# Weight scales of a cross-attention loop: sums of squares on ScalarE, TensorE and GpSimd, and two raw-weight buffers

## The chip, the cores and the metric

One Trainium2 chip, all 8 cores, one launch. Each core works on its own batch element and the cores never talk to each other. The metric is the device time in microseconds of the slowest core.

## The reference

Four residual blocks, run on x of shape (8, 256, 256) with a context of (8, 1601, 256). The first block is what matters here (cut; `hidden_states` is the layer norm of x, `cond` the context, and the block's result is added to x):

```python
...
q  = _ln(_fp8_linear_pertensor(ln_out, wq, wq_scale, q_in_scale))     # 16 heads of 128
k  = _ln(_fp8_linear_pertensor(ln_out, wk, wk_scale, k_in_scale))     # 8 groups of 128
v  = _fp8_linear_pertensor(ln_out, wv, wv_scale, v_in_scale)
core = _gqa(q, k, v)                                                  # self part, 256 keys
qx = _ln(_fp8_linear_pertensor(ln_out, wqx, wqx_scale, qx_in_scale))
kx, vx = split(einsum('bsi,oi->bso', cond, w_kv_x))                   # 1601 context tokens
xout = _gqa(qx, _ln(kx), vx)
catq = _div_clamp_fp8(concat([core, xout]), proj_smooth)
return einsum('bsi,oi->bso', catq, wproj) * (proj_in_scale * proj_w_scale)
```

The weights come in as fp32. The kernel keeps each as a pair of fp16 tensors (high part and remainder), multiplied beforehand by a scale that keeps them inside fp16's range. That scale need not be exact: it is divided out again when the products are read from PSUM. Three more blocks follow (a low-rank feed-forward, a linear attention and a ternary feed-forward with top-k); the change does not touch what they compute.

## The kernel before

Every queue is written out by hand, with a wait on a semaphore wherever one engine needs another. After a prologue (context scaled to fp16, linear-attention keys, first weights) comes a main loop over 8 groups G of heads. A group has 5 units r = 0 to 4: r = 0 is the self part (four score blocks of 256), r = 1 to 4 are the cross part (128 queries against 1601 keys each). `U = 5 G + r` counts the units.

In unit U each engine runs, in this order of its own queue:

- TensorE: `scores(U)` (into pS, once `s_free` tells that ScalarE has read the scores before), then transposes (`turn`) of the probabilities of unit U-1, products with the values (`outputs`), and "items": products and transposes that make the next group's queries, keys and values. The transposes of unit r = 0 wait on `p_ready` from VectorE.
- VectorE: `maxima(U)` (row maximum of the scores, L1229 and L1231), `take_turned` (a PSUM copy), `quantise`, then at r = 0 `package_scales(G + 2)`, at r = 4 `block_maxima(G + 3)` and `across()`, at r = 0, 1, 2 a third each of `split_weights(G + 2)` (high part and remainder), `probabilities(U)` (reciprocal, at r = 0 also the multiplication of xp and `p_ready`), statistics for the layer norms, `accumulate`.
- ScalarE: items read out of PSUM, `exps(U)` (waits on `max_ready`, gives `s_free`), copies of turned tiles. Items 10 to 16 turn queries and keys into fp16: each is staged by ScalarE (L590, L562) and its remainder is made by GpSimd (`low_part`, L429).
- GpSimd: `normalise` (L417 to L422), `low_part`, `round_outputs` (L436, L438). At r = 4 it runs the low parts of items 11, 13 and 14 and then two `round_outputs`; at r = 0 the low parts of items 15 and 16. `scores` of r = 1 wait for all seven low parts of the group.

A weight package p is 2048 columns for queries, keys and values (WMAIN) and, from p = 2, 1024 columns of projection weights (WPROJ) of group p - 2. There are 10; p = 8 and 9 hold projection weights alone. They land in one buffer `wraw`, so SyncE loads package p only after `w_made` has reached p, that is after package p - 1 has been split (r = 2 of a group). `block_maxima` takes the maximum of |w| per block of 128 columns, and `across` takes it over the 128 partitions (13 small VectorE instructions). `scales` clamps it, divides by 2^14 and takes the reciprocal.

## Time and profile before

| | before |
|---|---|
| median of 3 runs | 673.26 us (672.77 to 687.97) |
| profiled execution, device time | 671.18 us |
| its span, slowest core (core 4) | 669.4 us |
| spans of the 8 cores | 664.0 to 669.4 us |
| mean granted TensorE clock, 8 cores | 0.950 to 0.964 |
| busy: TensorE, VectorE, ScalarE, GpSimd | 82%, 76%, 53%, 45% |
| chain that ended last, by engine | VectorE 29%, TensorE 22%, issue 17%, GpSimd 3%, ScalarE 3% |
| raw weight loads (wg, wp) | 1024 KB in 6.1 us, 512 KB in 6.9 us |

Times are microseconds from the start of core 4's span. In a timeline row come the start, the length, the engine, the line of the kernel, the operation, what it writes and reads, how many instructions are merged into it, and in brackets how long the engine sat idle before it and which instruction ended that. A median above the profiled time is ordinary spread between executions.

### The profile page before, as it was taken

The numbers are of one execution on the slowest core, as the hardware profiler recorded it, in microseconds if no ns is written. First come the engines' busy times: TensorE is split into PE (matmuls) and PEld (weight loads), VectorE is DVE, ScalarE is ACT, GpSimd is POOL, SyncE is SP. The second block draws the span as 40 slices with busy tenths as digits, with TensorE's granted clock in tenths as the row PEclk, the third lists the DMA queues.
The fourth block names the chain that finished last, engine by engine and source line by source line (L and its number), as shares of the span: only waits on it lengthen the run. The fifth ranks groups of instructions, "written<-read, shape, count | busy, mean of one in ns | idle before, by whom it ended". The sixth has DMA issues, their size and how long they took to land.

```text
span 669.4 us, 10590 instructions; the slowest of 8 cores (664.0 to 669.4 us)
## 1 busy us (share of the span) xinstructions
PE 547.9 (82%) x3378; PEld 403.0 (60%) x3378; DVE 506.7 (76%) x1342; ACT 355.5 (53%) x676; POOL 301.6 (45%) x371
## 2 busy tenths in 40 slices
PE   0769999788789889889889888998988977887534
PEld 0327777556667677667668666686776764532122
DVE  4884774689988987997997998887685826579566
ACT  1451344356745754755664684584685375435520
POOL 2040044408716725734744662674571725444450
PEclk9977999799989989999999999999997989989959
DMA  7001001002002001100200200100253000000000
GB/s 205 21 0 64 1 23 72 1 1 96 1 1 94 1 1 50 47 1 1 94 1 1 95 1 1 32 1 1 67 195 126 0 1 1 0 1 1 0 0 16
DMA packets 5751, 22.15 MB, mean 33 GB/s; under 512 B 1216, under 2 KB 2368, under 8 KB 4288
## 3 DMA queue, kind: packets, MB, share of 16 engines
q1 hardware_dynamic: 5312, 21.41, 9.7%
q8 instruction: 27, 0.44, 0.3%
q14 instruction: 28, 0.23, 0.1%
q10 hardware_dynamic: 384, 0.07, 0.1%
HBM read 21.21 MB, written 0.26 MB: 32 GB/s over the span
## 4 chain that ended last, share of the span: by engine, by line
DVE 29%; PE 22%; issue 17%; DVEq 10%; POOLq 10%; POOL 3%; ACT 3%; DMA 2%; ACTq 2%; SPq 0%
PE pM L783 6%; PE pS L783 5%; DVEq L1232 4%; PE pS L985 3%; PE pO L783 3%; PE pT L970 3%; DVE wblk L1162 3%; DVE fm L1112 2%; DMA stage<-w_small 2%; DVE bnst_k L1218 2%; DVE w16m L1207 2%; DVE diag L1112 2%; ACTq L609 2%; PE pT L877 2%; ACT xp L606 2%
## 5 line engine op out<-in xcount | busy, mean ns | idle before, releaser
L783 PE MATMUL pO<-pT_cross,v 128*128 128x256 f32 (+3 forms) x442 | 97.2, 373 | 0.0
L783 PEld LDWEIGHTS pO<-pT_cross,v 128*128 128x128 f32 (+1 forms) x442 | 80.0, 197 | 8.7
L562 ACT ACTIVATE nat<-pM,gsp 128x256 f32<-128x256 f32 x82 | 36.3, 462 | 89.2 <-PE pM L783 87.4
L877 PE MATMUL pT<-ident,xp 128*128 128x128 f32 (+1 forms) x480 | 67.9, 282 | 15.2 <-DVE xp L1112 9.7
L783 PE MATMUL pS<-kx,qk 128*128 128x512 f16 (+1 forms) x384 | 72.3, 339 | 5.3 <-POOL kx L429 4.5
L606 ACT ACTIVATE xp<-pS,nmx,expscale 128x1601 f32<-128x1601 f32 x32 | 54.0, 1688 | 31.3 <-DVE nmx L1112 31.3
L877 PEld LDWEIGHTS pT<-ident,xp 128*128 128x128 f32 (+1 forms) x480 | 56.0, 144 | 19.6 <-DVE xp L1112 11.4
L1231 DVE TENSOR_REDUCE mx<-pS 128x1 f32<-128x1601 f32 x32 | 58.1, 1815 | 8.2 <-PE pS L783 8.1
L927 PE MATMUL pS<-bd_sb,ident 128*128 128x512 f32 x88 | 46.9, 664 | 18.9 <-DVEq L1539 10.2
L783 PEld LDWEIGHTS pS<-kx,qk 128*128 128x128 f16 x384 | 35.5, 99 | 43.0 <-POOL kx L429 5.3
L783 PE MATMUL pM<-w16m,ctx_space 128*128 128x256 f16 (+1 forms) x456 | 56.8, 273 | 0.5
L436 POOL TENSOR_TENSOR fsum<-fbf,fm 128x256 f32<-128x256 bf16 x32 | 22.5, 702 | 67.0 <-DVE fm L1113 65.7
L562 ACT ACTIVATE pT_cross<-pT 128x512 f32<-128x512 f32 (+1 forms) x96 | 43.4, 486 | 8.3 <-PE pT L877 2.8
L783 PEld LDWEIGHTS pM<-w16m,ctx_space 128*128 128x128 f16 (+1 forms) x456 | 43.1, 99 | 6.5 <-ACT v L562 1.4
L422 POOL TENSOR_TENSOR nat<-nat,rstd_n 128x1280 f32<-128x1280 f32 (+2 forms) x24 | 44.1, 1838 | 3.7 <-issue 0.4
L417 POOL TENSOR_TENSOR vare_n<-mv_q,eps_col 128x10 f32<-128x10 f32 x8 | 1.7, 210 | 95.0 <-DVE mv_q L1221 95.0
L927 PEld LDWEIGHTS pS<-bd_sb,ident 128*128 128x128 f32 x88 | 16.9, 209 | 45.5 <-DVEq L1539 20.6
L419 POOL TENSOR_TENSOR rstd_n<-vare_n,half_col 128x10 f32<-128x10 f32 (+2 forms) x24 | 38.5, 1605 | 3.4
L761 ACT ACTIVATE pT_cross<-xp,bound 128x1024 bf16<-128x1024 f32 x23 | 26.4, 1148 | 24.8 <-POOLq L471 19.7
L429 POOL TENSOR_TENSOR qk<-stage,qk 128x512 f16<-128x512 f32 (+1 forms) x24 | 24.0, 999 | 32.5 <-ACTq L594 32.5
L429 POOL TENSOR_TENSOR kx<-stage,kx 128x512 f16<-128x512 f32 (+1 forms) x32 | 31.2, 986 | 14.8 <-ACTq L594 13.7
L970 PE MATMUL pT<-bd_sb,xp 128*128 128x512 f32 (+1 forms) x52 | 28.4, 673 | 4.0 <-ACT pT_cross L695 3.5
(256 smaller groups left out, 1235.7 us busy)
## 6 DMA issues: line engine op xcount, KB each, us to landing
wraw<-wg SPq DMA_DIRECT2D x8, 1024.0 KB, 6.1
wraw<-wp SPq DMA_DIRECT2D x8, 512.0 KB, 6.9
nat<-factors SPq DMA_DIRECT2D x1, 2048.0 KB, 8.8
nat<-ctx_t SPq DMA_DIRECT2D x2, 800.5 KB, 9.0
w16m<-wsyn SPq DMA_DIRECT2D x1, 1024.0 KB, 6.4
w16m<-wout SPq DMA_DIRECT2D x1, 1024.0 KB, 9.2
stage<-w_small SPq DMA_DIRECT2D x1, 512.0 KB, 15.0
wraw<-w_small SPq DMA_DIRECT2D x2, 256.0 KB, 10.7
```

Of the source, the lines that this page charges most:

```text
L419: pool.tensor_tensor(rstd_n[:, 0:n], vare_n[:, 0:n], half_col[:, 0:n], ALU.pow)
L422: pool.tensor_tensor(rows_, rows_, rstd_n[:, 0:n].unsqueeze(2).to_broadcast([P, n, D]), ALU.mult).then_inc(norm_ready, 1)
L429: pool.tensor_tensor(o[1], stage[:, k % 2, 0:w], o[0], ALU.subtract).then_inc(lo_made, 1)
L562: return act.activation(o, i, ACT.Copy, scale=scale)
L606: i = act.activation(xp[:, b, 0:T], pS_all[:, 0:T], ACT.Exp, bias=nmx[:, b, 0:1], scale=expscale[:, 1:2], accum_out=rsum[:, b, 0:1])
L783: i = pe.matmul(o, a, b, start=first and n == 0, stop=last and n == len(pairs) - 1, skip_group_check=lax)
L877: i = pe.transpose(pT[c % 2][0:m, (t - lo) * P:(t - lo) * P + P], xp[:, b, at:at + m], ident[:])
L927: pe.matmul(pS[:, 3, :] if bank is None else bank, ident[:], bd_sb[:, 1, :], start=True, stop=True)
L970: pe.matmul(pT[o][0:m, :], lkT[:, o, t * P:t * P + m], bd_sb[:, 1, :], start=True, stop=True).then_inc(t_full[o], 1)
L1112: return dve.tensor_scalar(o, i, s1, None, op0)
L1231: dve.tensor_reduce(mx[:, b, 0:1], pS_all[:, 0:T], AX.X, ALU.max)
L1232: dve.drain()
```

## The change

The raw weights get two buffers, so package p is loaded once package p - 2 has been split. For packages 3 to 9 VectorE's `block_maxima` and `across` in the loop are dropped. ScalarE sums the squares of the package instead: at r = 1, behind its last item, over 1536 columns; at r = 2 over 512 and over 1024 (for packages 8 and 9 the 1024 alone). TensorE adds the three sums over the partitions by a product with ones, behind `scores` of r = 0. VectorE clamps what stands in PSUM, GpSimd takes the root by `pow` at the head of unit r = 0, and `package_scales` divides by 2^14 and takes the reciprocal. Packages 0, 1 and 2 keep the maxima. Some small tensors move: `fac_sb` into the second raw buffer, `fraw` onto `xn`, `fsum` onto `xT_space`; ScalarE's squares are dumped onto `b_syn_rows`, which is loaded later. The diff, without the lines of declarations and of these moves:

```diff
         wturn, wquad = sb("wturn", [P, 32]), sb("wquad", [32, 4])
         wall, wrow = sb("wall", [32, 1]), sb("wrow", [32, 32])
         wtop = sb("wtop", [P, 3])
+        max_in, wsquares, wroot = sb("max_in", [P, 1]), sb("wsquares", [P, 3]), sb("wroot", [P, 3])
+        wdump = b_syn_rows[:].bitcast(BF16)
         winv = sb("winv", [P, 3])
         rec = sb("rec", [P, 2, 3])
         comb = sb("comb", [P, 2, KC * 6])
...
         def finished_at(U, late):
             return [(g, h) for g, h, part, after in outputs_at(U) if part not in (HALF[0], TILE[0]) and after == late]
 
+        def raw_loads(p):
+
+            return sum((q < NG) + (q >= 2) for q in range(p % 2, p + 1, 2))
+
         def weight_parts(j, p):
 
             parts = []
             if p < NG:
-                raw_, w_ = [a.rearrange("p (k n) -> p k n", k=KC) for a in (wraw[:, 0:WMAIN], w16m[j][:, 0, :])]
+                raw_, w_ = [a.rearrange("p (k n) -> p k n", k=KC) for a in (wraw[j][:, 0:WMAIN], w16m[j][:, 0, :])]
                 wl_ = w16m[j][:, 1, :].rearrange("p (k n) -> p k n", k=KC)
                 for k in range(KC):
                     for c in range(4):
...
                 lo, hi = SEG[4]
                 parts.append((raw_[:, :, lo:hi], rec[:, j, 1:2], w_[:, :, lo:hi], wl_[:, :, lo:hi]))
             if p >= 2:
-                parts.append((wraw[:, WMAIN:], rec[:, j, 2:3], w16p[j][:, 0, :], w16p[j][:, 1, :]))
+                parts.append((wraw[j][:, WMAIN:], rec[:, j, 2:3], w16p[j][:, 0, :], w16p[j][:, 1, :]))
             return parts
 
         block = es.enter_context(nc.Block())
...
         def _(sp_):
             def load_package(p):
 
-                if p:
-                    sp_.wait_ge(w_made, p)
+                if p >= 2:
+                    sp_.wait_ge(w_made, p - 1)
                 if p < NG:
-                    sp_.dma_start(wraw[:, 0:WMAIN], wg[p]).then_inc(raw_in, 16)
+                    sp_.dma_start(wraw[p % 2][:, 0:WMAIN], wg[p]).then_inc(raw_in[p % 2], 16)
                 if p >= 2:
-                    sp_.dma_start(wraw[:, WMAIN:], wp[p - 2]).then_inc(raw_in, 16)
+                    sp_.dma_start(wraw[p % 2][:, WMAIN:], wp[p - 2]).then_inc(raw_in[p % 2], 16)
 
             for dst, src in [(xres[:, 0, :, :], x.rearrange("(s p) h -> p s h", p=P)), (colv[:], cols), (ident[:], ident_in)]:
                 sp_.dma_start(dst, src).then_inc(early_in, 16)
...
                 G, r = divmod(U, UNITS)
                 more = G + 1 < NG
                 outputs_done = finished_at(U - 1, 0) + finished_at(U - 1, 1) if U else []
+                if r == 0 and 1 <= G < NG:
+                    pool.wait_ge(wtop_ready, G)
+                    pool.tensor_tensor(wroot[:], wtop[:], root_col[:], ALU.pow).then_inc(wroot_ready, 1)
                 if r != 4:
                     for _ in outputs_done:
                         round_outputs()
...
                     act.drain().then_inc(staged, 1)
                 if n in LAST_OF_BATCH:
                     act.drain().then_inc(nat_in, 1)
+
+            def weight_squares(p, cols):
+
+                act.wait_ge(raw_in[p % 2], 16 * raw_loads(p))
+                main = wraw[p % 2][:, 0:WMAIN].rearrange("p (k n) -> p k n", k=KC)
+                for c in cols:
+                    if c < 2 and p < NG:
+                        part = [main[:, :, 0:6 * D], main[:, :, 6 * D:8 * D]][c]
+                        lo, hi = [(0, 6 * KC * D), (WPROJ, KC * 6 * D)][c]
+                        act.activation(wdump[:, lo:hi].rearrange("p (k n) -> p k n", k=KC), part, ACT.Square,
+                                       scale=max_in[:, 0:1] if c == 0 else 1.0, accum_out=wsquares[:, c:c + 1])
+                    if c == 2:
+                        act.activation(wdump[:, 0:WPROJ], wraw[p % 2][:, WMAIN:], ACT.Square, accum_out=wsquares[:, 2:3])
+                i = act.drain()
+                if 2 in cols:
+                    i.then_inc(squares_ready, 1)
 
             def exps(U):
                 u, b = U % UNITS, U % 2
...
                     take_turned(U - 1, 1)
                 for n, g in items_at(U, 3):
                     item(n, g, 3)
+                if r in (1, 2) and G + 3 < PACKAGES:
+                    weight_squares(G + 3, [[0], [1, 2]][r - 1])
                 if G == NG - 1 and r == 1:
 
                     act.wait_ge(syn_in, 16 * 2)
...
                     v = u - 1
                     for c in range(4):
                         w = min(512, T - 512 * c)
+                        if c == 2 and u == 1 and G > 0:
+                            pe.wait_ge(wtop_ready, G)
                         if c == 3:
 
                             pe.wait_ge(x_free, seen.n[id(x_free)])
                         i = product(pS[:, c, 0:w], three([qk16[:, j, a, 2 * S + v * P:2 * S + v * P + P] for a in range(2)],
                                                          [kx16[:, j, a, 512 * c:512 * c + w] for a in range(2)]))
                 i.then_inc(sc_full, 1)
+                if u == 0 and G > 0:
+
+                    pe.wait_ge(squares_ready, G)
+                    pe.matmul(pS[:, 2, 0:3], ones[:], wsquares[:], start=True, stop=True).then_inc(squares_full, 1)
 
             def turn(U, which):
...
             def block_maxima(p, k):
 
-                dve.wait_ge(raw_in, 16 * raw_loads(p))
+                dve.wait_ge(raw_in[p % 2], 16 * raw_loads(p))
                 lo, hi = (0 if p < NG else WMAIN) // D, (WMAIN if p < 2 else WMAIN + WPROJ) // D
-                dve.tensor_reduce(wblk[:, lo:hi], wraw[:, lo * D:hi * D].rearrange("p (b n) -> p b n", n=D), AX.X, ALU.max,
+                dve.tensor_reduce(wblk[:, lo:hi], wraw[p % 2][:, lo * D:hi * D].rearrange("p (b n) -> p b n", n=D), AX.X, ALU.max,
                                   apply_absolute_value=True)
                 dve.drain()
                 if p < NG:
...
                 if p >= 2:
                     dve.tensor_reduce(wmax[:, k % 4, 2:3], wblk[:, WMAIN // D:], AX.X, ALU.max)
 
-            def raw_loads(p):
-
-                return sum((q < NG) + (q >= 2) for q in range(p + 1))
-
             def package_scales(p, k):
                 j = p % 2
-                scales(k, 3, TOP, winv[:], rec[:, j, :])
+                if p < 3:
+                    scales(k, 3, TOP, winv[:], rec[:, j, :])
+                else:
+
+                    dve.wait_ge(wroot_ready, p - 2)
+                    ts(winv[:], wroot[:], 1.0 / TOP, ALU.mult)
+                    dve.drain()
+                    dve.reciprocal(rec[:, j, :], winv[:])
+                    dve.drain()
                 if p < NG:
                     ts(comb[:, j, :], col["in_blocks"], rec[:, j, 0:1], ALU.mult)
                     ts(gsp[:, j, 0:3], colv[:, S_AT:S_AT + 3], winv[:, 0:1], ALU.mult)
...
                     i = dve.scalar_tensor_tensor(out=ctx16[:, 1, k, lo:hi], in0=full_ctx[:, k * T + lo:k * T + hi], scalar=cinv[:, 1:2],
                                                  in1=ctx16[:, 0, k, lo:hi], op0=ALU.mult, op1=ALU.subtract)
                 i.then_inc(ctx_ready, 1)
+            dve.tensor_reduce(max_in[:], col["in_blocks"], AX.X, ALU.max, apply_absolute_value=True)
             dve.reciprocal(inv_smooth[:], col["smooth"])
             dve.tensor_tensor(out_scale[:], col["s_in"], col["s_p"], ALU.mult)
             dve.drain()
...
                 turns = 0 < U <= STEPS
                 if U < STEPS:
                     maxima(U)
+                if r == 0 and 1 <= G < NG:
+                    dve.wait_ge(squares_full, G)
+                    ts(wtop[:], pS[:, 2, 0:3], TINY, ALU.max).then_inc(wtop_ready, 1)
                 if turns:
                     take_turned(U - 1, 0)
                 quantise(U, 0)
                 if r == 0 and G < NG:
                     package_scales(G + 2, G + 5)
-                if r == 4 and G + 3 < PACKAGES:
-                    block_maxima(G + 3, G + 6)
-                    across()
                 if r == 0 and G < NG:
                     split_weights(G + 2, 0)
                 if U == 2:
```

## Rows read from the trace of the kernel before

**Rows 1.** Windows: length; busy PE, PEld, DVE, ACT, POOL; clock; DMA share; GB/s

```profile
329.40:383.08 53.68, 47.31 (x340) 37.61 (x338) 47.50 (x138) 33.01 (x67) 28.39 (x27) 1.00 0.09 31
...
242.00:246.00 4.00, 2.56 (x19) 2.50 (x20) 3.68 (x11) 1.03 (x3) 1.13 (x2) 0.72 0.00 0
```

**Rows 2.** Timeline of VectorE, group 3's unit r = 4 to r = 1

```profile
329.40 1.82 DVE L1231 TENSOR_REDUCE mx<-pS 128x1 f32<-128x1601 f32 x1
...
332.03 3.34 DVE L1162 TENSOR_REDUCE wblk<-wraw 128x24 f32<-128x3072 f32 x1
...
339.22 0.17 DVE L1240 RECIPROCAL rinv<-rsum 128x1 f32<-128x1 f32 x1
...
340.93 1.21 DVE L1229 TENSOR_REDUCE mx<-pS 128x4 f32<-128x1024 f32 x1
...
343.32 0.17 DVE L1112 TENSOR_SCALAR winv<-wtop 128x3 f32<-128x3 f32 x1
...
352.10 1.82 DVE L1231 TENSOR_REDUCE mx<-pS 128x1 f32<-128x1601 f32 x1
```

**Rows 3.** Timeline of ScalarE, the same stretch and two units more

```profile
331.55 1.69 ACT L606 ACTIVATE xp<-pS,nmx,expscale 128x1601 f32<-128x1601 f32 x1 [1.50 <-DVE nmx L1112]
...
338.25 0.63 ACT L562 ACTIVATE kx<-stage 128x512 f16<-128x512 f32 x1
...
360.94 0.47 ACT L562 ACTIVATE nat<-pM,gsp 128x256 f32<-128x256 f32 x1 [2.60 <-PE pM L783]
...
373.25 0.47 ACT L562 ACTIVATE nat<-pM,gsp 128x256 f32<-128x256 f32 x1 [2.60 <-PE pM L783]
```

**Rows 4.** Timeline of TensorE, the same stretch

```profile
336.62 1.47 PE L783 MATMUL pS<-qk 128*128 128x256 f16 x12
...
341.06 0.33 PE L832 MATMUL pM<-ident,nat 128*128 128x128 f32 x1 [1.25 <-DVE xres L1287]
...
350.98 1.09 PE L877 MATMUL pT<-ident,xp 128*128 128x128 f32 x8 [1.79 <-DVE xp L1112]
```

**Rows 5.** Timeline of GpSimd, the same stretch

```profile
338.98 1.16 POOL L429 TENSOR_TENSOR kx<-stage,kx 128x512 f16<-128x512 f32 x1 [1.07 <-ACTq L594]
...
342.54 0.67 POOL L438 TENSOR_TENSOR catT<-fsum,fm 128x256 f16<-128x256 f32 x1
...
343.37 1.54 POOL L429 TENSOR_TENSOR kx<-stage,kx 128x512 f16<-128x512 f32 x2 [0.16 <-issue]
```

**Rows 6.** Groups by form: count | busy us, mean ns | idle us before

```profile
L409 POOL TENSOR_TENSOR rstd<-vare,half_col 128x1 f32<-128x1 f32 x8 | 4.5, 558 | 1.1
...
L419 POOL TENSOR_TENSOR rstd_n<-vare_n,half_col 128x5 f32<-128x5 f32 x8 | 9.4, 1172 | 1.1
...
L734 ACT ACTIVATE kx<-w16m 128x2048 bf16<-128x2048 f32 x2 | 3.8, 1910 | 0.2
...
L734 ACT ACTIVATION_READ_ACCUMULATOR kx<-w16m 128x1 f32 x2 | 0.4, 186 | 0.0
...
L1032 PE MATMUL pM<-absum,ones 128*128 128x2 f32 x2 | 0.3, 216 | 0.0
```

**Rows 7.** Timeline of VectorE, units r = 0 of groups 1 and 6

```profile
181.55 0.17 DVE L1112 TENSOR_SCALAR winv<-wtop 128x3 f32<-128x3 f32 x1
...
448.26 0.17 DVE L1112 TENSOR_SCALAR winv<-wtop 128x3 f32<-128x3 f32 x1
...
456.12 1.83 DVE L1231 TENSOR_REDUCE mx<-pS 128x1 f32<-128x1601 f32 x1 [0.63 <-PE pS L783]
```

**Rows 8.** Timeline of GpSimd, the same two units

```profile
181.59 0.67 POOL L438 TENSOR_TENSOR catT<-fsum,fm 128x256 f16<-128x256 f32 x1
...
447.44 0.68 POOL L436 TENSOR_TENSOR fsum<-fbf,fm 128x256 f32<-128x256 bf16 x1
```

**Rows 9.** Timeline of the prologue, ScalarE and TensorE

```profile
14.48 1.28 ACT L661 ACT_TABLE_LOAD   x1 [14.48 <-PE pT L793]
...
19.65 8.22 PE L927 MATMUL pS<-bd_sb,ident 128*128 128x512 f32 x12 [5.26 <-DMA bd_sb<-wf]
```

29 lines of the change are left out of this document (16 added, 13 removed).

## The prediction, made before the changed kernel was run

> **What bounds the kernel now.** I read the page first (spans and clocks of the cores, busy shares, the chain that ended last), then one period of the main loop by windows, then that period engine by engine in the timelines, and last the same units in the first and last groups. The page is an average over stages; the windows are of more use. One period, from the maxima of r = 4 in group 3 to those in group 4, is 53.68 us, and in it VectorE is busy for 47.50 us, TensorE for 47.31, ScalarE for 33.01 and GpSimd for 28.39 [rows 1]. VectorE and TensorE are equally full, so a period can't lose what VectorE loses unless TensorE and the queues between them follow. VectorE's own timeline shows two parts of the period. At r = 4 it does the maxima of the scores, then `block_maxima` and `across`, which fill it from 332.03 to 339.22, 7.2 us; then it reaches the maxima of r = 0 at 340.93, the package scales at 343.32 and the maxima of r = 1 at 352.10 [rows 2].
>
> The reader should see that the 7.2 us lie in a place where the others aren't waiting for VectorE. The exponentials of r = 4 start at 331.55, before the block maxima begin, and from there ScalarE stages items 11, 13 and 14 back to back until 338.25 + 0.63 = 338.88 [rows 3]. GpSimd makes the last low part from 338.98 to 340.14 [rows 5]. Then come two `round_outputs`, four instructions, to 342.54 + 0.67 = 343.21, and the low parts of items 15 and 16 from 343.37 [rows 5]. TensorE has the scores of r = 0 done at 336.62 + 1.47 = 338.09 [rows 4], 2.8 us before VectorE looks at them. So two things follow r = 4's maxima: VectorE's chain, and a chain ScalarE, GpSimd that ends at 343.21. Today VectorE arrives at the scales at 343.32, as good as together with it.
>
> **What is removed.** 7.2 us of VectorE in each of five periods (packages 3 to 7); in two later ones the reduction covers 1,024 columns in place of 3,072. The clamp stays, at another place. Worth of it in VectorE's queue: up to 5 x 7.2 = 36 us. What it gains at once: the maxima of r = 0 may start at 338.1, and `accumulate` comes earlier, so TensorE's 1.25 us wait for it [rows 4] goes. Neither ends a chain: the exponentials of r = 0 stand behind ScalarE's staging, and p_ready stands behind VectorE's scales and splits.
>
> **What is added, step by step.**
>
> *GpSimd's root and its place.* `pow` on one column takes 0.56 us and on five 1.17 us [rows 6]; a line through both gives (1.17 - 0.56) / 4 = 0.15 a column and 0.86 for three, with 0.56 and 1.17 as the ends. It is the first instruction of unit r = 0 in GpSimd's queue, so it stands behind the two `round_outputs` of r = 4. It can't start before 343.21 + 0.16 = 343.37 and ends at 344.23. VectorE is at that point early: it clamps at about 339.7, copies a turned tile and then waits some 3 us for the root. `package_scales` then starts its multiplication at 344.27 where it was at 343.32 [rows 2]: 0.95 us later. Behind the waiting VectorE are the scales, the first third of the split, the probabilities of r = 0 (for which TensorE already waits 1.79 us [rows 4]), `quantise` and the maxima of r = 1. All of them shift by 0.95, and from r = 1 on the exponentials wait for the maxima as before (1.50 us at r = 4 [rows 3] is one such wait), so nothing takes the shift up again. Groups 2 to 5: 4 x 0.95 = 3.8 us; ends 4 x 0.65 = 2.6 and 4 x 1.26 = 5.0.
>
> *Group 1* has no `accumulate` at r = 4 and VectorE was earlier: its scales started at 181.55 [rows 7], while GpSimd's rounds end at 181.59 + 0.67 = 182.26 [rows 8]. Root from 182.42 to 183.28, scales at 183.32: 1.8 us later.
>
> *Groups 6 and 7* (packages 8 and 9, little to scale and to split). In group 6 the scales started at 448.26 [rows 7]. The rounds begin at 447.44 [rows 8] and take 343.21 - 340.14 = 3.07 us where VectorE leaves them alone [rows 5], so the root is there at 447.44 + 3.07 + 0.16 + 0.86 = 451.53, 3.3 us later. Of that the wait of 0.63 us ahead of the maxima at 456.12 [rows 7] takes a part, and so does the slack behind the exponentials. I take 1.4 us, between 0 and 3.3. In group 7, with nothing left to scale after it, I expect TensorE's own work to hide the same shift and take 0, again between 0 and 3.3.
>
> The Trainium skill ("SBUF — State Buffer", on the shared port pair) says that a VectorE instruction in a two-port mode and a GpSimd instruction exclude each other for their whole length. By that rule group 6's split, which now meets the low parts of items 15 and 16 and not the rounds, would be held until they end, and the sum would be about 0.7 us higher. The trace agrees with the rule in so far as the rounds are stretched there.
>
> *The low parts of items 15 and 16* move behind the root: 343.37 + 0.86 + 1.54 = 345.8. The scores of r = 1 wait on them, but these are then complete by 348.2, 5 us before VectorE's maxima at 353.0. Cost 0.
>
> *ScalarE's squares.* 2,048 columns with a sum take 1.91 us and reading the sum 0.19 [rows 6]; 512 columns take 0.63 and 1,601 take 1.69 [rows 3]. So 1,536 columns take about 1.6 and 1,024 about 1.1: 1.8 us at the end of r = 1, and 0.63 + 1.1 + 2 x 0.19 = 2.1 us at the end of r = 2. The first stands where ScalarE sits idle for 2.60 us before 360.94, the second where it sits idle for 2.60 us before 373.25 [rows 3], both waiting for TensorE. Cost 0, with 0.5 us of cover left; without cover each microsecond goes straight into r = 2 and r = 3.
>
> *TensorE's product* with ones: two passes of 0.22 us [rows 6], behind the scores of r = 0 and ahead of item 15, which waits for a staging buffer there anyway. Cost 0 (at most 0.4). The wait on `wtop_ready` at r = 1 is long over.
>
> *The loads.* Package p comes a period earlier, in the same quiet places. Only package 1 is new at the start: 1,024 KB behind everything else. The small loads of `wf` from the other queue, for which TensorE waits 5.26 us until 19.65 [rows 9], share the engines with it. At the first slice's 205 GB/s that is 5 us at worst and 0 if it stays behind; I take 0.2, as it is issued last. One more small reduction in the prologue is in that.
>
> *TensorE's clock.* VectorE's delay lengthens TensorE's wait before p_ready from 1.79 to about 2.9 us. In group 2, in the same place, the granted clock of a 4 us stretch was 0.72 [rows 1]: 56% of it at half speed, 1.1 us of work lost; group 4 stayed at 1.00. I expect the half-speed stretches in groups 3 to 6 too. TensorE has slack there, so I take 0.3 of the 1.1 us each: 1.2 us (0 to 4.4).
>
> **Sum:** 3.8 + 1.8 + 1.4 + 0 + 0.2 + 1.2 = 8.4 us. The profiled execution took 671.18 (span 669.4 and 1.8 around it) and becomes 679.6; the median of the runs is 2.1 above it, 673.26, and becomes 681.7, in round numbers 681.5. Slightly slower, within 2%.
>
> **The rivals.**
>
> *A, the forecast:* the root is bound by GpSimd's queue. 0.73.
>
> *B, the root is not the last to come.* If GpSimd reached `pow` before 341, or it counted for less than its queue shows, the scales would start when VectorE is ready, at 341.0, 2.3 us earlier than now. In groups 2 to 5 that is 9.2 us, with some 1.6 in group 1 by the same reckoning 11 us: 662. Against it stand the 343.21 [rows 5] and the order of the queue. It decides for a gain as soon as the root lands before 343.3. 0.10.
>
> *E, the whole 7.2 us comes through,* because staging and rounds move with VectorE in a way that I don't see: 673 - 36 = 637. Against it: the exponentials of r = 4 start before the removed work [rows 3]. 0.05.
>
> *C, the clock.* The longer waits bring half speed in every group and its full loss of 1.1 us, or longer stretches, on the path: 3.2 us and more on top, 685 to 689. For it speaks group 2. 0.09.
>
> *D, a table switch.* The trace has one table load of 1.28 us, at 14.48 [rows 9], for all functions used so far. Should Square need another table, each batch of squares is bracketed by two loads, 2.6 us: 1.8 + 2.6 - 2.6 and 2.1 + 2.6 - 2.6, 3.9 us a group, 27 us in seven: about 708. 0.03, as exponentials, copies, ReLU, signs and magnitudes share one table. The Trainium skill ("ScalarE: Activation LUTs", table sets) warns that a function outside the active set costs a switch of about 2.7 us, and says that the cheap functions sit in every set; by the first the result would be the 708, by the second nothing.
>
> **How the numbers follow.** About 2% is what a measurement of this kernel can tell from no change: below 659.8 is faster, above 686.7 slower. Faster: E and a little of B, 0.06. Slower: D, the upper half of C and a tail of A, 0.10. The same: 0.84. The range of 669 to 689 holds A with its bounds (root, group 6, clock) and C; outside remain B, E and D with 0.18.
>
> **What would show it.** Right: in the timeline of VectorE an idle time of about 3 us ahead of `winv` in groups 2 to 5, ended by GpSimd's `wroot`; the root right behind `catT`, 0.86 us long; the period at r = 4 some 1 us longer than 53.68; ScalarE's squares inside the former 2.60 us gaps; VectorE's busy time lower by 40 us. Wrong: no idle time ahead of `winv`; a root that starts before the second `catT` ends; idle time of TensorE at items 4 and 8 ended by ScalarE (squares too long); table loads in the loop; or a period below 53.

## The result and the profile after

| | before | after |
|---|---|---|
| median of the runs on one chip | 674.23 us (4 runs) | 686.85 us (4 runs) |
| ratio, 95% interval | | 1.0214 (1.0165 to 1.0264) |
| span of core 4 in the profiled execution | 669.4 us | 681.4 us |
| VectorE busy on core 4, instructions | 506.7 us, 1342 | 468.8 us, 1237 |

The changed kernel is slower by about 2%, 12.6 us in the medians, where 8.4 were forecast. In each of its four executions the slowest cores were two with a lower mean granted clock (0.873 to 0.908), 1.8 to 7.7 us slower than the slowest core above 0.92, so here and in all runs below I read the parts from cores above 0.92, and a set in which nearly all executions had such cores gave no ratio. In the profiled one these are cores 6 and 7; cores 0 to 3 have 0.909 to 0.915. Two lines of the core list, then core 4's lines on busy time and on the chain that ended last:

```profile
core 4: 681.4 us, clock 0.940
...
core 6: 692.0 us, clock 0.873
```

```profile
PE 557.5 (82%) x3392; PEld 412.4 (61%) x3392; DVE 468.8 (69%) x1237; ACT 372.5 (55%) x710; POOL 305.7 (45%) x379
...
PE 27%; DVE 20%; issue 20%; POOLq 12%; DVEq 6%; ACT 6%; POOL 6%; ACTq 1%; DMA 1%; SPq 0%
```

VectorE lost 38 us of work, and its share of the chain went from 29% to 20%; TensorE's went from 22% to 27% and GpSimd's own from 3% to 6%. The same unit as in [rows 2], now in the changed kernel (VectorE's timeline of core 4: start, length, engine, line, operation, what it writes and reads, idle time before it and what ended that):

```profile
329.99 1.82 DVE L1271 TENSOR_REDUCE mx<-pS 128x1 f32<-128x1601 f32 x1
...
333.98 0.16 DVE L1280 RECIPROCAL rinv<-rsum 128x1 f32<-128x1 f32 x1 [1.28 <-ACTq L637]
...
336.97 0.88 DVE L1327 SCALAR_TENSOR_TENSOR xres<-pM,proj_scale,xres 128x256 f32<-128x256 f32 x2 [2.07 <-PE pM L813]
338.85 1.22 DVE L1269 TENSOR_REDUCE mx<-pS 128x4 f32<-128x1024 f32 x1 [1.01 <-PE pS L813]
340.15 0.88 DVE L1148 TENSOR_SCALAR nmx<-mx,expscale 128x4 f32<-128x4 f32 x1
340.95 0.15 DVE L1148 TENSOR_SCALAR wtop<-pS 128x3 f32<-128x3 f32 x1
...
345.14 1.11 DVE L1148 TENSOR_SCALAR winv<-wroot 128x3 f32<-128x3 f32 x1 [3.45 <-POOL wroot L523]
...
348.28 0.75 DVE L1148 TENSOR_SCALAR w16m<-wraw,comb 128x256 f16<-128x256 f32 x3
...
354.45 1.82 DVE L1271 TENSOR_REDUCE mx<-pS 128x1 f32<-128x1601 f32 x1
```

GpSimd's timeline of the same stretch:

```profile
339.84 1.16 POOL L437 TENSOR_TENSOR kx<-stage,kx 128x512 f16<-128x512 f32 x1 [1.08 <-ACTq L606]
...
342.61 0.67 POOL L444 TENSOR_TENSOR xT_space<-fbf,fm 128x256 f32<-128x256 bf16 x1 [0.16 <-issue]
343.42 0.67 POOL L446 TENSOR_TENSOR catT<-xT_space,fm 128x256 f16<-128x256 f32 x1
344.25 0.85 POOL L523 TENSOR_TENSOR wroot<-wtop,root_col 128x3 f32<-128x3 f32 x1 [0.16 <-issue]
345.07 1.54 POOL L437 TENSOR_TENSOR kx<-stage,kx 128x512 f16<-128x512 f32 x2
```

Where the removed 7.2 us went can be read off: VectorE now stands idle for 1.28 us (exponentials), 2.07 and 1.01 us (TensorE's projection and scores) and 3.45 us, that last time until GpSimd's root. The root stands right behind the second `catT`, is 0.85 us long, and the multiplication that follows takes 1.11 us where it took 0.17 [rows 2], because GpSimd's low parts start 0.07 us ahead of it: it ends at 346.25, as the first of them does (345.07 + 1.16, the length of the one at 339.84, is 346.23). From the maxima of r = 4 to those of r = 1 it is 354.45 - 329.99 = 24.46 us here, where it was 352.10 - 329.40 = 22.70 [rows 2].

This unit is the longest of the four in groups 2 to 5. The others took 23.82, 24.07 and 23.82 us, where the kernel before took 22.79, 22.70 and 22.70. In group 2 (VectorE of core 4, the kernel before, then the changed one) the scales start 13.92 and 14.86 us behind the maxima of r = 4:

```profile
221.77 1.82 DVE L1231 TENSOR_REDUCE mx<-pS 128x1 f32<-128x1601 f32 x1
...
235.69 0.17 DVE L1112 TENSOR_SCALAR winv<-wtop 128x3 f32<-128x3 f32 x1
```

```profile
219.03 1.82 DVE L1271 TENSOR_REDUCE mx<-pS 128x1 f32<-128x1601 f32 x1
...
233.89 1.11 DVE L1148 TENSOR_SCALAR winv<-wroot 128x3 f32<-128x3 f32 x1 [3.44 <-POOL wroot L523]
```

ScalarE's squares (its timeline, units r = 1 and r = 2 of group 4):

```profile
361.59 1.57 ACT L618 ACTIVATE b_syn_rows<-wraw,max_in 128x1536 bf16<-128x1536 f32 x1
363.06 0.20 ACT L618 ACTIVATION_READ_ACCUMULATOR b_syn_rows<-wraw,max_in 128x1 f32 x1
364.30 0.47 ACT L574 ACTIVATE nat<-pM,gsp 128x256 f32<-128x256 f32 x1 [1.04 <-PE pM L813]
...
374.51 1.05 ACT L621 ACTIVATE b_syn_rows<-wraw 128x1024 bf16<-128x1024 f32 x1
...
376.61 0.47 ACT L574 ACTIVATE nat<-pM,gsp 128x256 f32<-128x256 f32 x1 [0.95 <-PE pM L813]
```

They fill the former gaps and leave 1.04 and 0.95 us of them. TensorE waits longer for the probabilities of r = 0, and what follows runs in part at half speed, a granted clock of 0.63 over 4 us (its timeline, then the windows of core 4, with the columns of [rows 1]):

```profile
353.33 1.80 PE L913 MATMUL pT<-ident,xp 128*128 128x128 f32 x8 [3.58 <-DVE xp L1148]
```

```profile
354.00:358.00 4.00, 4.00 (x28) 3.81 (x27) 3.00 (x5) 2.00 (x2) 1.34 (x2) 0.63 0.00 0
...
569.00:579.00 10.00, 7.65 (x36) 6.89 (x36) 7.14 (x3) 3.54 (x7) 9.33 (x4) 0.83 0.01 2
579.00:589.00 10.00, 9.57 (x43) 7.28 (x42) 1.70 (x6) 5.75 (x7) 0.00 (x0) 0.66 0.00 0
```

The eight transposes took 1.09 us behind a wait of 1.79 [rows 4]; now it is 1.80 behind 3.58. The two later windows lie 30 to 50 us behind the last maxima of scores, in what I call the tail. The kernel before, core 5, has in the matching place:

```profile
570.00:580.00 10.00, 9.56 (x53) 6.86 (x52) 3.25 (x11) 5.99 (x7) 1.79 (x3) 1.00 0.00 0
```

All parts of core 4's span, cut at the starts of the maxima (the marks are VectorE's `mx` instructions):

| stretch | before | after | difference | forecast |
|---|---|---|---|---|
| start to first maxima | 127.6 | 122.9 | -4.7 | +0.2 |
| group 0 (to its r = 4) | 40.9 | 41.1 | +0.3 | 0 |
| group 1 | 53.3 | 55.1 | +1.7 | +1.8 |
| groups 2 to 5 | 215.0 | 223.1 | +8.1 | +3.8, clock +0.9 |
| group 6 | 50.1 | 50.9 | +0.8 | +1.4, clock +0.3 |
| group 7 | 46.8 | 46.5 | -0.3 | 0 |
| tail | 135.8 | 142.0 | +6.2 | 0 |
| span | 669.4 | 681.4 | +12.0 | +8.4 |

The first line is spread between cores: the first small weights reach them at 14.2 to 18.2 us before and at 14.4 to 17.8 after, core 4 being the latest of one and the earliest of the other. The loop alone grew by 10.5 us. The tail is worked on below: 136 us on seven cores before and 141.1 on one, 142 to 143 on all eight in this execution of the changed kernel. In its other three executions eight cores have a whole span of 675.7 to 677.5 us, which leaves no room for the loop of this one and a tail of 142, so the long tail is not the changed kernel's rule.

### The profile page after: what moved, and what is told of

The parts are those of the page before. It is cut to its first block, busy times and chain, and to the rows that moved or that the text cites. A ratio compares the mean times of both kernels' runs of the same rounds, so it can differ in the third digit from the quotient of the medians.

```text
span 692.0 us, 10508 instructions; the slowest of 8 cores (681.4 to 692.0 us)
## 1 busy us (share of the span) xinstructions
PE 589.8 (85%) x3392; PEld 432.3 (62%) x3392; DVE 464.0 (67%) x1237; ACT 372.7 (54%) x710; POOL 305.4 (44%) x379
## 4 chain that ended last, share of the span: by engine, by line
PE 36%; issue 19%; DVE 16%; POOLq 11%; ACT 5%; POOL 5%; DVEq 5%; DMA 2%; ACTq 1%; SPq 0%
PE pM L813 9%; PE pS L813 8%; PE pO L813 7%; PE pT L913 4%; PE pS L1021 3%; PE pT L1006 3%; POOLq L445 3%; ACT xp L634 2%; POOLq L447 2%; DMA stage<-w_small 2%; ACT stage L602 2%; DVEq L1272 2%; POOL kx L437 1%; POOLq L479 1%; DVE w16m L1247 1%
## 5 line engine op out<-in xcount | busy, mean ns | idle before, releaser
L813 PE MATMUL pO<-pT_cross,v 128*128 128x256 f32 (+3 forms) x442 | 103.8, 391 | 0.0
L813 PEld LDWEIGHTS pO<-pT_cross,v 128*128 128x128 f32 (+1 forms) x442 | 84.0, 205 | 10.7
L913 PE MATMUL pT<-ident,xp 128*128 128x128 f32 (+1 forms) x480 | 73.0, 297 | 18.2 <-DVE xp L1148 13.7
L813 PE MATMUL pS<-kx,qk 128*128 128x512 f16 (+1 forms) x384 | 75.7, 350 | 6.9 <-POOL kx L437 4.8
L913 PEld LDWEIGHTS pT<-ident,xp 128*128 128x128 f32 (+1 forms) x480 | 60.7, 153 | 22.7 <-DVE xp L1148 15.6
L963 PE MATMUL pS<-bd_sb,ident 128*128 128x512 f32 x88 | 53.6, 747 | 14.5 <-DMA bd_sb<-wf 6.9
L813 PE MATMUL pM<-w16m,ctx_space 128*128 128x256 f16 (+1 forms) x456 | 60.4, 284 | 0.5
L444 POOL TENSOR_TENSOR xT_space<-fbf,fm 128x256 f32<-128x256 bf16 x32 | 21.4, 669 | 73.2 <-DVE fm L1149 72.0
L813 PEld LDWEIGHTS pM<-w16m,ctx_space 128*128 128x128 f16 (+1 forms) x456 | 45.1, 103 | 7.4 <-issue 1.1
L1280 DVE RECIPROCAL rinv<-rsum 128x1 f32<-128x1 f32 (+1 forms) x40 | 6.5, 163 | 41.7 <-ACTq L637 41.7
```

What stands on the lines that cost most here:

```text
L444: pool.tensor_tensor(fsum, fbf[:, k % 2, :], fm[:, k % 2, :], ALU.add)
L813: i = pe.matmul(o, a, b, start=first and n == 0, stop=last and n == len(pairs) - 1, skip_group_check=lax)
L913: i = pe.transpose(pT[c % 2][0:m, (t - lo) * P:(t - lo) * P + P], xp[:, b, at:at + m], ident[:])
L963: pe.matmul(pS[:, 3, :] if bank is None else bank, ident[:], bd_sb[:, 1, :], start=True, stop=True)
```

## The experiments

The theory is that of the forecast: GpSimd's root is last to come, because of its place in the queue. Its rivals are the squares on ScalarE, the two buffers with their loads, VectorE's work itself, and the granted clock. Each ratio is to the kernel before, run in the same set on the same chip. "Period" is the mean over groups 2 to 5 from r = 4 to r = 4: 53.75 us on core 4 before, 55.77 after. It has two parts, which tell the causes apart: r = 4 to r = 1 (22.72 before, 24.04 after, means of four) and r = 1 to r = 4 (31.02 and 31.73).

**The root left out.** VectorE's own multiplication in place of GpSimd's root, so the scales are not the weights' own:

```diff
-                if r == 0 and 1 <= G < NG:
-                    pool.wait_ge(wtop_ready, G)
-                    pool.tensor_tensor(wroot[:], wtop[:], root_col[:], ALU.pow).then_inc(wroot_ready, 1)
...
-                    dve.wait_ge(wroot_ready, p - 2)
+                    dve.drain()
+                    ts(wroot[:], wtop[:], 0.01, ALU.mult)
+                    dve.drain()
```

> The changed kernel without GpSimd's root: VectorE multiplies the clamped sums by a constant in its place, so the scales are wrong and nothing waits for GpSimd. Squares, ones product and both buffers stay. Theory (VectorE waits 3.45 us for GpSimd's root, which stands behind the two round_outputs, and is then held 0.9 us more by the low parts): the package scales start at about 341.5 on the scale of group 3 to 4 in place of 345.1, the period falls from 55.7 to 52 (51.5 to 53.5), the time to 660 (655 to 670), ratio to the kernel before about 0.98. Rival 'squares': if ScalarE's squares or the ones product were the cost, the period stays at 55 to 56 and the ratio at 1.02. Rival 'clock': half speed in the stretch at r = 1 stays although VectorE is early, period about 54.7.

Measured: period 52.4 us, r = 4 to r = 1 21.36 us, median 668.06, ratio 0.9959 (0.9910 to 1.0008). VectorE's timeline, core 4:

```profile
334.92 0.17 DVE L1145 TENSOR_SCALAR winv<-wroot 128x3 f32<-128x3 f32 x1
...
343.92 1.82 DVE L1270 TENSOR_REDUCE mx<-pS 128x1 f32<-128x1601 f32 x1
```

No wait, 0.17 us, and 3.4 us less in the period, with squares, product and buffers in place. The rivals "squares" and "clock" are out as the main cause, and so are the product with ones and VectorE's clamp. The total came out higher than the 0.98 expected, for the tail: 137.8 to 142.4 us.

**The root one unit earlier.** Product, clamp and root at r = 4:

```diff
-                if r == 0 and 1 <= G < NG:
-                    pool.wait_ge(wtop_ready, G)
+                if r == 4 and G + 3 < PACKAGES:
+                    pool.wait_ge(wtop_ready, G + 1)
                     pool.tensor_tensor(wroot[:], wtop[:], root_col[:], ALU.pow).then_inc(wroot_ready, 1)
...
+                            if u == 4 and G + 3 < PACKAGES:
+                                pe.wait_ge(squares_ready, G + 1)
+                                pe.matmul(pS[:, 3, 256:259], ones[:], wsquares[:], start=True, stop=True).then_inc(squares_full, 1)
...
                     dve.tensor_reduce(mx[:, b, 0:1], pS_all[:, 0:T], AX.X, ALU.max)
+                    if u == 4 and U // UNITS + 3 < PACKAGES:
+                        dve.wait_ge(squares_full, U // UNITS + 1)
+                        ts(wtop[:], pS[:, 3, 256:259], TINY, ALU.max).then_inc(wtop_ready, 1)
```

> The root is still GpSimd's, but the ones product, the clamp and the root move one unit ahead, to r = 4, where the root comes before the low part of item 11 and long before the rounds. Theory: the scales then start when VectorE is ready, at about 341.3, no idle time ahead of winv, period 52 to 53 (after 55.7, before 53.7), ratio about 0.985 (0.975 to 1.0); some of it may go back where winv and comb now meet GpSimd's rounds (up to 1 us a period). Rival 'squares': period 55 to 56, ratio 1.02. Rival 'two buffers': the same 1.02, as the loads are unchanged.

Measured: period 52.5, median 668.56, ratio 0.9964 (0.9916 to 1.0012). VectorE and then GpSimd, core 4:

```profile
332.98 0.15 DVE L1145 TENSOR_SCALAR winv<-wroot 128x3 f32<-128x3 f32 x1
...
335.88 1.68 DVE L1145 TENSOR_SCALAR w16m<-wraw,comb 128x256 f16<-128x256 f32 x3
...
342.99 1.82 DVE L1268 TENSOR_REDUCE mx<-pS 128x1 f32<-128x1601 f32 x1
```

```profile
326.12 0.85 POOL L523 TENSOR_TENSOR wroot<-wtop,root_col 128x3 f32<-128x3 f32 x1
...
335.69 1.59 POOL L437 TENSOR_TENSOR kx<-stage,kx 128x512 f16<-128x512 f32 x2 [0.16 <-issue]
```

The root is done 6 us before it is wanted and costs nothing. The low parts now fall on the first split, which takes 1.68 us in place of the 0.75 it takes in the changed kernel: part of the gain goes back to GpSimd in another place. The loop, from first to last maxima, fell to 397.5 to 400 us (before 404 to 406), and the tail was 139 to 143 on every core of this execution, which takes most of the gain back: the ratio is not 0.985.

**The root between the two `round_outputs`:**

```diff
+                if r == 0 and G >= 1:
+                    round_outputs()
...
                 if r == 4:
-                    for _ in outputs_done:
+                    for _ in outputs_done[:1]:
                         round_outputs()
```

> Root between the two round_outputs of r = 4 instead of behind both; nothing else moves. Theory: the root lands at about 343.4 in place of 345.1, winv is ready at 343.7 to 344.5 (the second pair of rounds can hold the multiplication as the low parts do now), period 53.7 to 54.6, ratio 1.000 to 1.012. Rival (the place in GpSimd's queue does not matter): ratio stays 1.02.

Measured: period 54.2 to 54.5, r = 4 to r = 1 22.86, ratio 1.0089 (1.0061 to 1.0117). The wait ahead of `winv` is halved, and its hold shortened (core 4):

```profile
342.40 0.63 DVE L1150 TENSOR_SCALAR winv<-wroot 128x3 f32<-128x3 f32 x1 [1.81 <-POOL wroot L523]
```

Moving the root past one pair of instructions, 1.64 us of GpSimd's queue (342.61 to 344.25 in the changed kernel), brought 1.3 us a period on core 4. Group 6, outside this mean, grew by 1.7 us to 52.6. The place in the queue is the cause in groups 2 to 5.

**The factor folded into the clamp,** so that no multiplication follows the root:

```diff
-                    ts(wtop[:], pS[:, 2, 0:3], TINY, ALU.max).then_inc(wtop_ready, 1)
+                    ts(wtop[:], pS[:, 2, 0:3], TINY, ALU.max, TOP ** -2, ALU.mult).then_inc(wtop_ready, 1)
...
-                    pool.tensor_tensor(wroot[:], wtop[:], root_col[:], ALU.pow).then_inc(wroot_ready, 1)
+                    pool.tensor_tensor(winv[:], wtop[:], root_col[:], ALU.pow).then_inc(wroot_ready, 1)
...
-                    ts(winv[:], wroot[:], 1.0 / TOP, ALU.mult)
-                    dve.drain()
```

> The factor 1/TOP goes, squared, into the clamp ahead of the root, and GpSimd writes winv itself: the one multiplication after the root, which took 1.11 us in place of 0.17 beside GpSimd's low parts, is gone. Theory (the hold on that instruction is on the path): period 55.7 - 0.7 to 1.1 = 54.6 to 55.0, ratio about 1.013 (1.009 to 1.018). Rival (the hold moves to the next multiplication, comb, or is hidden): period unchanged, ratio 1.02.

Measured: period 54.8 to 55.1 (core 4 54.90), ratio 1.0093 (1.0058 to 1.0128). VectorE, core 4:

```profile
346.23 0.18 DVE L1217 RECIPROCAL rec<-winv 128x3 f32<-128x3 f32 x1 [3.45 <-POOL winv L523]
346.48 0.86 DVE L1148 TENSOR_SCALAR comb<-colv,rec 128x12 f32<-128x12 f32 x1
```

The wait of 3.45 us is unchanged. The reciprocal, which follows at once, is not held (0.18); the multiplication behind it is (0.86 where 0.23 is free), so part of the hold moved on, and 0.44 us of r = 4 to r = 1 is gone (24.04 to 23.60); some 0.2 of it is the multiplication itself, which takes 0.17 unheld. The other half of the gain lies between r = 1 and r = 4, 31.73 to 31.30, which is also what keep_clock has below.

**The removal alone,** in the kernel before; every later package uses an early package's maxima:

```diff
-                    package_scales(G + 2, G + 5)
+                    dve.wait_ge(raw_in, 16 * raw_loads(G + 2))
+                    package_scales(G + 2, 5)
-                if r == 4 and G + 3 < PACKAGES:
-                    block_maxima(G + 3, G + 6)
-                    across()
```

> The kernel before with the removal alone: block_maxima and across are gone from the loop, all later packages use an early package's maxima (so the scales are of another package), one raw buffer, no squares, no root. Theory (the 7.2 us were covered by ScalarE's staging and GpSimd's rounds, so the most the removal can give is what root_early and root_left_out showed): period 52.2 to 52.6 in place of 53.7, first to last maxima about 398 in place of 405, ratio 0.985 to 0.997 with part of it returned in the tail. Rival E of the prediction (the whole 7.2 us comes through): period 46.5, ratio 0.95.

Measured: period 52.05 us on the six undisturbed cores, r = 4 to r = 1 20.96, loop 396.5 to 400.3 us, tail 135.5 to 141.9; no ratio. VectorE of core 0, the maxima of r = 4 in groups 1 and 5, four periods apart:

```profile
217.32 1.82 DVE L1231 TENSOR_REDUCE mx<-pS 128x1 f32<-128x1601 f32 x1
...
425.58 1.82 DVE L1231 TENSOR_REDUCE mx<-pS 128x1 f32<-128x1601 f32 x1
```

Of 7.2 us of VectorE's work 1.7 were on the path. This is what the removal is worth here if its replacement costs nothing, and rival E of the prediction (period 46.5) is out.

**Maxima in addition to the root:**

```diff
                     package_scales(G + 2, G + 5)
+                if r == 4 and G + 3 < PACKAGES:
+                    block_maxima(G + 3, G + 6)
+                    across()
```

> The changed kernel with block_maxima and across put back at r = 4, their results unused: VectorE has its 7.2 us again and the root as well. Theory (GpSimd's root decides when the scales start, VectorE only waits for it): period 55.2 to 56.2 as in the changed kernel (55.7), VectorE's wait ahead of winv shrinks from 3.45 to 0.5 to 1.5 us, ratio 1.015 to 1.027. Rival (VectorE's work is on the path as well): period 57 or more, ratio 1.035 or more.

Measured: period 55.2 to 55.6 on undisturbed cores, r = 4 to r = 1 24.05 (the changed kernel: 24.04); no ratio. VectorE, core 4:

```profile
348.00 1.12 DVE L1148 TENSOR_SCALAR winv<-wroot 128x3 f32<-128x3 f32 x1 [1.16 <-POOL wroot L523]
```

With all of its work given back, VectorE still waits, 1.16 us, and the unit is as long as without it. In the changed kernel the whole saving is spent waiting.

**Two buffers alone,** scales by maxima in every package:

```diff
-                if p < 3:
+                if True:
                     scales(k, 3, TOP, winv[:], rec[:, j, :])
...
+                if r == 4 and G + 3 < PACKAGES:
+                    block_maxima(G + 3, G + 6)
+                    across()
...
-                if r in (1, 2) and G + 3 < PACKAGES:
-                    weight_squares(G + 3, [[0], [1, 2]][r - 1])
```

> The second half of the change alone: two raw buffers and loads a package earlier, weight scales by VectorE's block maxima as before, no squares, no ones product, no root. Theory (the loads cost nothing, prologue unchanged): period 53.7, ratio 0.996 to 1.004. Rival (loads, or the moved temporary rows, are part of the cost): ratio above 1.005, the start of the loop or the period longer.

Measured: period 53.84 to 53.93 (before 53.68 to 53.75), first maxima at 123.6 to 125.7 us (before 122.2 to 127.6), spans 665.1 to 671.2; no ratio. The buffers and the loads cost some 0.2 us a period, not a part of any size.

**The changed kernel without squares:**

```diff
-                if r in (1, 2) and G + 3 < PACKAGES:
-                    weight_squares(G + 3, [[0], [1, 2]][r - 1])
+                if r == 2 and G + 3 < PACKAGES:
+                    act.wait_ge(raw_in[(G + 3) % 2], 16 * raw_loads(G + 3))
+                    act.drain().then_inc(squares_ready, 1)
...
+            pool.memset(wsquares[:], 100.0)
```

> The changed kernel without ScalarE's squares: the sums are a constant written once (so the scales are wrong), while the ones product, the clamp, GpSimd's root and the waits between them stay. Theory (the squares lie in ScalarE's idle time and cost nothing): period 55.5 to 55.8 as in the changed kernel, ratio 1.015 to 1.025. Rival 'squares' (3.9 us a group on ScalarE delay items 4 and 8 and TensorE behind them): period 55.0 or less, ratio 1.012 or less.

Measured: period 55.4 to 55.75, both parts as in the changed kernel (23.96 and 31.62 on core 4), ratio 1.0155 (1.0039 to 1.0270). The squares cost nothing that shows in the loop.

**TensorE kept at work** behind the scores of r = 1:

```diff
+                if r == 1 and 1 <= G < NG:
+                    stay_busy(3, pT[1][:], t_free[1])
                 if turns:
                     turn(U - 1, 0)
```

> The changed kernel with three filler products on TensorE (0.87 us each) at r = 1 of groups 1 to 7, inside its 3.58 us wait for the probabilities of r = 0. They keep TensorE from standing idle there; nothing else is changed. Theory (the half-speed stretch behind that wait costs 0.3 to 0.8 us a period): the granted clock of the 4 us behind the wait is 1.00 in place of 0.63, the 8 transposes take 1.1 us in place of 1.8, period 54.9 to 55.4 in place of 55.7. Rival 1 (TensorE has slack there, the clock costs nothing): clock 1.00 and period unchanged at 55.7. Rival 2 (the full 1.5 us of lost work is on the path): period 54.2. Rival 3 (the fillers come late and delay the turn): period 56 or more.

Measured: period 55.32 to 55.38, ratio 1.0116 (1.0055 to 1.0177). TensorE's timeline and the window of core 4:

```profile
349.26 2.74 PE L963 MATMUL pT<-bd_sb,ident 128*128 128x512 f32 x6
353.00 1.09 PE L913 MATMUL pT<-ident,xp 128*128 128x128 f32 x8 [1.00 <-DVE xp L1150]
```

```profile
354.00:358.00 4.00, 3.63 (x29) 2.97 (x27) 2.75 (x4) 2.03 (x3) 1.34 (x2) 1.00 0.01 4
```

The granted clock is 1.00 where it was 0.63, and the transposes take 1.09 us again. From r = 4 to r = 1 nothing moved (24.02); from r = 1 to r = 4 it is 31.30 in place of 31.73. So the half speed behind VectorE's delay costs 0.4 us a period, and rival 2 (1.5 us, all of it on the path) is out. The fillers have a price of their own elsewhere: group 6, where the changed kernel takes 50.9 us, takes 52.0.

**Two fillers in the tail,** added to root_early:

```diff
             def turn_tiles(ready, between=0):
                 for s in range(ST):
+                    if s:
+                        stay_busy(between)
...
             stay_busy(BUSY[1])
-            turn_tiles(xn_ready)
+            turn_tiles(xn_ready, 2)
```

What called for it is seen in two cores of one execution, that of fold_scale: windows of 2 us behind TensorE's wait of 2.44 us (core 0) and 2.43 us (core 6). First core 0, with a tail of 136.2 us, then core 6, with 141.0:

```profile
570.00:572.00 2.00, 1.85 (x12) 1.55 (x11) 2.00 (x2) 0.95 (x2) 1.86 (x2) 1.00 0.00 0
...
582.00:584.00 2.00, 2.00 (x9) 1.39 (x8) 1.35 (x4) 0.00 (x0) 0.19 (x1) 1.00 0.00 0
```

```profile
570.00:572.00 2.00, 2.00 (x12) 1.96 (x11) 2.00 (x2) 0.59 (x2) 1.86 (x2) 0.57 0.03 8
...
582.00:584.00 2.00, 2.00 (x5) 0.86 (x5) 0.72 (x3) 0.00 (x0) 0.00 (x0) 0.50 0.00 0
```

The same program in the same order falls to half speed on one core and not on the other. On core 6 there are two stretches of it: right behind the wait, and again from about 581 us on, 12 us later; between them, from 574 to 580, the granted clock is back at 1.00.

> root_early plus two filler products of 0.87 us each on TensorE inside its 2.4 us wait for VectorE between the two tiles of the second turn_tiles in the tail. Theory (the stretch from last maxima to the end is 136 us where TensorE keeps a granted clock of 1.00 through the following 25 us and 141 to 143 where it falls to 0.5, and that wait decides it): the tail is 136 to 138 on every core, the loop as in root_early (398), spans 656 to 661, ratio 0.984 to 0.992. Rival (the tail's half speed does not hang on that wait): tail 139 to 143, ratio 0.994 to 0.999 as root_early.

Measured: tail 138.0 to 138.4 us on six cores, 135.4 and 139.1 on the others, where root_early had 139.2 to 142.9; undisturbed spans 660.0 to 662.2 (root_early 661.9 to 665.2). No ratio; 660 to 662 where 656 to 661 were expected. TensorE of core 4, the products right behind the wait and the two that stand where core 6 above fell a second time, in root_early and then here:

```profile
553.72 3.07 PE L813 MATMUL pS<-xT_space,wraw 128*128 128x128 f32 x16
...
566.55 2.06 PE L1106 MATMUL pS<-bd_sb,ident 128*128 128x512 f32 x2
```

```profile
554.87 1.95 PE L813 MATMUL pS<-xT_space,wraw 128*128 128x128 f32 x16
...
565.46 2.03 PE L1108 MATMUL pS<-bd_sb,ident 128*128 128x512 f32 x2
```

The first group takes 1.95 us on all eight cores now (2.62 to 3.29 on root_early's six cores above 0.94): with the wait filled the first stretch at half speed is gone. The later pair still takes 1.41 us or more on seven of the eight cores, where it takes 1.10 on the core with the tail of 135.4: the second stretch does not hang on this wait. That is why the tail fell by some 3 us and not by 5.

**The kernel before with the same fillers.**

```diff
             stay_busy(BUSY[1])
-            turn_tiles(xn_ready)
+            turn_tiles(xn_ready, 2)
```

> The kernel before with the two fillers in the tail alone, to tell the tail from the change. Theory: its tail is 135.6 to 136.6 on seven cores and 141.1 on one; the fillers take the 141 away and cost 0 to 1.5 elsewhere: 136 to 138 on all, period 53.7, ratio 0.995 to 1.001. Rival (the fillers do nothing to the tail): some cores at 141 still, ratio 1.00.

Measured: tail 135.4 to 138.2 on all eight cores, period 53.69, ratio 0.9989 (0.9946 to 1.0032). The single 141 is gone; two cores have 137.8 and 138.2, which none had before (135.6 to 136.6 on seven), and the time is the same. So the fillers are no gain in themselves here.

**The best of the parts:** root_early, fold_scale and the fillers together.

```diff
+                        ts(wtop[:], pS[:, 3, 256:259], TINY, ALU.max, TOP ** -2, ALU.mult).then_inc(wtop_ready, 1)
...
+                if r == 4 and G + 3 < PACKAGES:
+                    pool.wait_ge(wtop_ready, G + 1)
+                    pool.tensor_tensor(winv[:], wtop[:], root_col[:], ALU.pow).then_inc(wroot_ready, 1)
...
-            turn_tiles(xn_ready)
+            turn_tiles(xn_ready, 2)
```

> Candidate that should beat both kernels: root at r = 4 (root_early), factor 1/TOP folded into the clamp (fold_scale), two fillers in the tail (early_tail). Theory: VectorE is the last to come at r = 0 now, so the multiplication taken out (0.15 us and the wait for its result, some 0.25 us) shortens the period from 52.5 to 52.2 or 52.3; tail 136 to 138; spans of undisturbed cores 658 to 661; ratio to the kernel before 0.983 to 0.990. Rival (GpSimd's operations hold the next instruction instead): period 52.5, ratio 0.986 to 0.992.

Measured: period 52.1 us on every core, tail 138 on six and 141.6 on two (these two at a granted clock of 0.81 in the tail), spans 658.1 to 663.1, median 670.37 (before in the same set 675.52), lowest 664.83 (671.59), ratio 0.9841 (0.9734 to 0.9948). The maxima of r = 4 in groups 1 and 5, VectorE of core 4:

```profile
218.24 1.82 DVE L1268 TENSOR_REDUCE mx<-pS 128x1 f32<-128x1601 f32 x1
...
426.70 1.82 DVE L1268 TENSOR_REDUCE mx<-pS 128x1 f32<-128x1601 f32 x1
```

It is faster than the kernel before, and its period lies within 0.1 us of the removal alone (52.05). The idea of the change was sound; the place of the root spent it.

## Why the prediction was right, and where it was not

The direction and the mechanism held: slightly slower, with VectorE waiting 3.45 us for a root that stands right behind the second `catT` and takes 0.85 us (0.86 forecast). 686.85 lies inside the range of 669 to 689, and above the forecast of 681.5. Against the same session's 674.23 the rise is 12.6 us where the sum had 8.4, and the interval of the ratio, 1.0165 to 1.0264, leaves open on which side of 2% it lies. That the total stayed in the range is in part the width of the range: the loop alone grew by 10.5 us where its terms gave 8.2, and by an estimate from these rows (673.26 + 10.5) would have made 684; the rest came from the tail and from the cores at a lower clock, neither of them in the sum. Point by point:

- *Root behind `round_outputs`, groups 2 to 5, 4 x 0.95.* The start of the scales was right, what follows it was mis-sized. In three of the four groups they start 0.95 us later against r = 4's maxima (14.86 to 14.87 for 13.91 to 13.92), as forecast. In the unit shown above they start 345.14 - 329.99 = 15.15 us behind them: 1.23 later. Gap, root and hand-over take 1.05, GpSimd's rounds end 0.29 later against r = 4, and before VectorE had come 0.11 behind them: 1.05 + 0.29 - 0.11 = 1.23. Then the step missed a term: I had the shift end at the start of `winv`, at its old length of 0.17. GpSimd's low parts, which I had moved behind the root at a cost of 0, hold it for 0.94 us more. Some 0.8 of that returns, as `comb` and `gsp`, held before (0.75 and 0.47), are free now (0.23 and 0.22), and in this unit alone a gap of 0.43 ahead of `cat_scale` is new. The split starts 18.29 us behind the maxima where it was 16.53, and 1.03 to 1.13 later in the other three groups. In the mean over four groups r = 4 to r = 1 grew by 1.32 us, not 0.95: 5.3 us, not 3.8, and above the upper end of 5.0 that I had given.
- *Where the shared access was put.* I applied it to the split of group 6 alone, which took 0.75 us, unheld. The Trainium skill ("SBUF — State Buffer", "Who interferes with whom") says that whichever of the two starts first holds the pair for its whole instruction, and that a reduction never takes part. The runs agree where I looked: `winv` 1.11 us beside the low parts and 0.17 with none, the first split 1.68 in place of 0.75 in root_early, and the reciprocal right behind the root is not held (0.18). By that rule the hold belonged to the very instruction that follows the root.
- *TensorE's clock, 0.3 in groups 3 to 6.* Right in kind, too small. From r = 1 to r = 4 it took 0.71 us more (31.02 to 31.73), of which keep_clock gives back 0.43. The other 0.28 has no cause that I have shown; the fillers may cost some of it themselves. Over groups 2 to 5 that is 2.8 us where 0.9 stood.
- *Group 1, 1.8:* 1.7, right. *Group 7, 0:* -0.3, right. *Group 6, 1.4 and 0.3 of clock:* 0.8. The scales start 3.4 us later, as forecast (3.3); the unit behind the root grew by 1.83 us and the rest of the group gave 1.08 back (30.76 to 29.68).
- *Squares, product, loads, prologue:* next to no cost: squares by no_squares, loads by two_buffers (some 0.2 us a period), and all of them with the product and the clamp by root_left_out, whose period of 52.4 lies 0.35 above the removal alone. The squares took 1.57 + 0.20 us in the first gap (1.8 forecast).
- *The tail, not in the sum at all.* It took 6.2 us more on core 4. It is no fixed part of the change: in no_squares, whose loop is that of the changed kernel, six of eight cores have 136 us, and so have seven of eight in fold_scale, with squares and root in place. I had looked for the clock only where VectorE's delay reached it, and one of the eight cores of before already showed the longer value.
- *The rivals.* B: the runs root_left_out and root_early carried out its condition, and the gain was 1.2 to 1.3 us a period, not 2.3, as TensorE's projection and scores (2.16 and 1.01 us of wait) and the low parts come next. E: disproved by the removal alone. D: no table load in the loop. (The 708 adds 2.6 us a batch; by the price that the prediction quotes from the Trainium skill ("ScalarE: Activation LUTs", table sets), 2.7 us a switch, the two switches would be an estimated 5.4 us, so the 708 does not follow from that price.) C: the measured time lies in its 685 to 689, only in part by its mechanism (of the 2.8 us from r = 1 to r = 4 in groups 2 to 5, keep_clock gives 1.7 back) and for the rest by the terms above, the tail and the lower clock of the slowest cores. Its 0.09, and 0.10 for slower than 2%, were too little for a sum that stood 5 us under that bound, with a clock term that I had given 0 to 4.4 us.

## What to carry to other kernels

A saving on a full engine is worth only what the engine's place on the path is worth: take the work away alone, without its replacement, and read the period; here 1.7 of 7.2 us. When work is replaced, what counts is where the replacement stands in its new queue: against the removal alone (52.05 us a period) the root's version at the head of r = 0 cost 3.7 us and the one at the head of r = 4, with the factor folded in, 0.1. And price the first instruction behind such a hand-over at what it takes beside what the other engine runs next, not at what it takes alone.

## What the runs showed that I had not expected

The tail of this kernel has several lengths on cores that run the same program in one execution. It is 135 to 137 us where TensorE keeps its full speed through the 20 us behind the wait of 2.4 us shown above (core 0 of fold_scale: 1.00 in every window). With one stretch at half speed in these 20 us it is mostly about 138, with two 139 to 142; cores at a clock of 0.81 in the tail, as most were in the profiled execution of the changed kernel, have 141 to 143 in part for that reason. The clock stays at 1.00 behind a wait of 2.44 us on one core and falls to about half speed behind one of 2.43 us on another. Two fillers of 0.87 us inside that wait took the first stretch away on every core of three runs; the second stretch, some 10 us later, stayed on seven of eight cores in early_tail, and what tips it stays open. I counted the tails above 138.5 us, each from one execution: one of eight cores before, eight in the changed kernel and in root_early, five in root_left_out, in the removal alone and in maxima_too, two in no_squares, in keep_clock and in root_between, one in fold_scale and in two_buffers. So it follows neither the squares nor the root, and a comparison of whole times at this size needs the tail beside the loop.
